# Order of squares, mean square, x transposes and gates in a Mamba-2 mixer step

## The diff under test

Four orders are changed; nothing is computed otherwise. On ScalarE the square of chunk c - 1 stands before the state copies of chunk c, and the last square directly behind the last state copies. On VectorE the taps of tile 9 stand behind the rsqrt steps and the diagonals. On TensorE the transposes of x tiles 2 to 5 wait for those four silus alone, and the last projection tile stands before the second x transposes. On ScalarE one gate goes ahead of the first half of `y_hi`, and two ahead of the second.

```diff
         def x_pair(s, par, pair, e):
 
-            pe.wait_ge(s_silu, 1 + (s + 1) * NCONV)
+            pe.wait_ge(s_silu, 1 + s * NCONV + (NCONV if e else 2 + JT // 2))
             pe.wait_ge(s_xs, 1 + s * 2 * NC + 4 * pair + 2 * e)
...
                 tile(s + 1, IN_TAIL[4])
+                tile(s + 1, IN_TAIL[5])
                 x_pair(s + 1, 1 - par, 0, 1)
-                tile(s + 1, IN_TAIL[5])
                 pe.wait_ge(s_free, 1 + (s + 2) * NPROJ)
...
             for c in range(1, NC):
                 if proj:
                     conv_in(s + 1, IN_CHUNK[c][0])
+                squares(s, par, c - 1)
                 state(s, c)
+                if c == NC - 1:
+                    squares(s, par, c)
                 if proj:
                     conv_in(s + 1, IN_CHUNK[c][1])
-                squares(s, par, c - 1)
-                if proj:
                     gate_in(s + 1, other, IN_CHUNK[c][2] - NCONV)
                     silu(s + 1, other, LATE[c])
                     silu(s + 1, other, IN_CHUNK[c][0])
-            squares(s, par, NC - 1)
...
+            if proj:
+                gate_in(s + 1, other, IN_TAIL[3] - NCONV)
             y_hi(s, par, 0)
-            if proj:
-                gate_in(s + 1, other, IN_TAIL[3] - NCONV)
-            y_hi(s, par, 1)
             if proj:
                 gate_in(s + 1, other, IN_TAIL[4] - NCONV)
                 gate_in(s + 1, other, IN_TAIL[5] - NCONV)
+            y_hi(s, par, 1)
...
-            if proj:
-                convs(s + 1, IN_TAIL[0:1])
-            else:
+            if not proj:
                 head(3)
             dve.wait_ge(s_ssq, 1 + s + 1)
...
             if proj:
+                convs(s + 1, IN_TAIL[0:1])
                 dt_b_g(s + 1, 1 - par)
```

More of the change, by code:

```diff
@@ L630, in step @@
                 silu(s + 1, other, IN_TAIL[0])
-            y_hi(s, par, 0)
             if proj:
                 gate_in(s + 1, other, IN_TAIL[3] - NCONV)
-            y_hi(s, par, 1)
+            y_hi(s, par, 0)
             if proj:
```

## The computation

```python
zxbcdt = u @ W_in.T                       # 512 -> z 1024, xBC 1152, dt 16
dt = softplus(zxbcdt[..., D_INNER + CONV_DIM:] + dt_bias)
xBC = conv_b + sum(xp[:, w:w + l, :] * conv_w[:, w] for w in range(4))
xBC = silu(xBC)                           # x, B, C
y = _chunked_ssd(x, dt, A, Bm, Cm)        # chunks of 64 positions
y = y + x * D[None, None, :, None]
y = y * silu(z)
y = y * rsqrt(mean(y * y, axis=-1) + EPS) * norm_w
return y @ W_out.T
```

## Where the time went without the edit

| what | value |
|---|---|
| median of 3 runs | 884.3 us (883.81 to 885.54) |
| the profiled execution's own time | 883.84 us |
| its span | 882.1 us |
| TensorE, matmul | 717.0 us busy, 81% |
| VectorE | 672.9 us busy, 76% |
| ScalarE | 528.6 us busy, 60% |
| GpSimd | 322.8 us busy, 37% |
| mean granted TensorE clock | 0.965 |

### Its profile

How to read it: one execution, slowest core, us unless ns; L and a number is a source line. 1 busy time by engine, 2 the same in 40 slices (tenths; PEclk the granted TensorE clock), 3 DMA queues, 4 the chain that set the end, 5 groups by cost and what they waited for, 6 DMA issues and landing times.

```text
span 882.1 us, 14865 instructions
## 1 busy us (share of the span) xinstructions
PE 717.0 (81%) x4976; PEld 417.9 (47%) x4976; DVE 672.9 (76%) x1267; ACT 528.6 (60%) x1055; POOL 322.8 (37%) x303
## 2 busy tenths in 40 slices
PE   0258788988879878889888885756699999999997
PEld 0246555664656555656656543322234444444443
DVE  5586698696785985986978799899887667875671
ACT  4665765766657756656667553345666676666651
POOL 6001042151150340431512312256776566566640
PEclk9988899999999999999999996979989999999999
DMA  9115010300301202102003033300000000010012
GB/s 341 49 20 121 1 28 1 98 2 7 95 1 43 56 2 75 28 1 89 11 1 75 5 129 109 119 1 0 1 0 1 1 1 1 1 48 1 1 66 77
DMA packets 16439, 37.67 MB, mean 43 GB/s; under 512 B 3616, under 2 KB 3808, under 8 KB 15328
## 3 DMA queue, kind: packets, MB, share of 16 engines
q1 hardware_dynamic: 16352, 36.59, 14.0%
HBM read 27.41 MB, written 9.18 MB: 41 GB/s over the span
## 4 chain that ended last, share of the span: by engine, by line
issue 35%; PE 33%; DVE 15%; POOL 11%; ACT 6%; POOLq 0%; DVEq 0%; DMA 0%; ACTq 0%
POOL late L731 7%; PE f_pQ L1284 7%; PE f_pQ L1285 7%; PE f_pD L1296 4%; PE f_pD L1297 4%; PE f_pD L1298 4%; POOL xn L723 3%; PE pA L327 1%; PE pA L329 1%; PE pA L328 1%; DVE wf L1462 1%; POOL late L745 1%; DVE acc L842 1%; DVE f_parts_b L1470 1%; DVE f_parts_a L1470 1%
## 5 line engine op out<-in xcount | busy, mean ns | idle before, releaser
L327 PE MATMUL pA<-m_xt_h,early_w_in_h 128*128 128x259 f16 x576 | 162.2, 282 | 54.5 <-DVE early_w_in_l L1038 23.5
L731 POOL TENSOR_TENSOR late<-late 128x256 f32<-128x256 f32 (+2 forms) x96 | 77.1, 803 | 284.2 <-ACT late L597 278.1
L328 PE MATMUL pA<-m_xt_l,early_w_in_h 128*128 128x259 f16 x576 | 160.5, 279 | 0.0
L329 PE MATMUL pA<-m_xt_h,early_w_in_l 128*128 128x259 f16 x576 | 160.3, 278 | 0.0
L1403 POOL TENSOR_TENSOR f_parts_a<-f_parts_a,f_parts_b 128x512 f32<-128x512 f32 x88 | 114.6, 1303 | 116.1 <-DVE f_parts_b L1470 116.1
L842 DVE SCALAR_TENSOR_TENSOR acc<-raw,conv_w,acc 128x256 f32<-128x256 f32 x216 | 102.3, 514 | 6.6 <-ACT raw L538 3.7
L1470 DVE SCALAR_TENSOR_TENSOR f_parts_a<-f_pQ,early_gsc,f_parts_a 128x512 f32<-128x512 f32 x88 | 65.8, 747 | 49.9 <-ACT f_parts_a L1330 43.7
L1330 ACT ACTIVATE f_parts_a<-f_pQ,early_gsc 128x512 f32<-128x512 f32 x88 | 60.4, 686 | 72.2 <-PE f_pQ L1285 71.6
L327 PEld LDWEIGHTS pA<-m_xt_h,early_w_in_h 128*128 128x128 f16 x576 | 57.5, 100 | 89.4 <-issue 30.3
L1284 PE MATMUL f_pQ<-early_w_in_l,early_word 128*128 128x512 f16 x176 | 71.8, 408 | 30.4 <-DVE f_parts_b L1470 14.3
L1285 PE MATMUL f_pQ<-early_w_in_l,early_word 128*128 128x512 f16 x176 | 71.3, 405 | 0.0
(11 more groups left out here) (212 smaller groups left out, 1558.2 us busy)
## 6 DMA issues: line engine op xcount, KB each, us to landing
late<-in_w_in SPq DMA_DIRECT2D x4, 1152.0 KB, 13.5
early_reused<-in_u SPq DMA_DIRECT2D x8, 512.0 KB, 5.0
seg_r<-seg_scratch SPq DMA_DIRECT2D x16, 256.0 KB, 5.2
late<-in_u SPq DMA_DIRECT2D x8, 512.0 KB, 3.7
x_scratch<-late SPq DMA_DIRECT2D x8, 512.0 KB, 2.8
out<-f_o SPq DMA_DIRECT2D x3, 1024.0 KB, 4.5
decay<-in_w_out SPq DMA_DIRECT2D x1, 2048.0 KB, 8.1
early_w_in_h<-x_scratch SPq DMA_DIRECT2D x2, 1024.0 KB, 5.8
```

Source lines behind the costliest of these rows:

```text
L327: nc.tensor.matmul(out, a_h, b_h, start=start, stop=False)
L328: nc.tensor.matmul(out, a_h, b_l, start=False, stop=False)
L329: return nc.tensor.matmul(out, a_l, b_h, start=False, stop=stop)
L731: pool.tensor_tensor(q[:, 0:m], q[:, 0:m], q[:, m:2 * m], ALU.add).then_inc(s_sum, 1)
```

## Forecast, written ahead of the run

VectorE's gapless stretch from first convolution taps to the last tile's taps was taken to set the mean square. 0.5 + 0.75 less 0.25 gave 1.0 us in each of 7 steps: 7 us, 877.3 us, range 872.5 to 882.5.

## On the chip

The edit cost 1.4% of the run time.

The changed kernel takes 896.48 us (median of 4 runs, 894.95 to 897.65) beside 884.05 us for the kernel before on the same chip. The ratio is 1.0138, with a 95% interval of 1.0119 to 1.0158: it is 12.4 us slower, where 7 us less were forecast.

The account below looks back on a forecast made before the run.

Parts of the forecast that it names:

- the last projection tile fills its wait for the x products: On TensorE in the mixer: the last projection tile would occupy the wait for the x products; no size of its own.
- with the squares earlier the sums should end before VectorE is through with the statistics, so the mean square starts at about 311.6 and the diagonal is ready 1.4 us earlier: GpSimd's sums end before VectorE's statistics; mean square at about 311.6 us, diagonal 1.4 us earlier.
- 0.25 us a step for all collisions: Deduction from the forecast gain of 1.25 us in each projecting step: about 0.25 us for collisions.
- The taps behind the diagonal: On VectorE: last tile's taps (1.53 us) fill time behind the diagonal; normalisation of y gains the idle 0.55, say 0.5 us.
- The gates: On ScalarE: two gates (0.82 us) no longer stand between copies and table load, which moves up 0.75 us a step.
- The strongest way to a loss that the prediction named: Squares delay state copies, scan and bank releases; gates give nothing: 5 us lost, 889.6 us; held unlikely, chance of slower 0.06.

## Review

### Why the prediction was wrong

The forecast was 7 us less, 1.0 us in each of seven steps; measured were 12.4 us more.

**Main cause.** TensorE's clock falls behind an idle gap that the new order makes. Before, TensorE waited three times ahead of the first scan of the next block, with work in between: 1.07 us for the x products, 0.92 us for a gate, 0.33 us for the mixing. After the change the first wait is still there, 1.28 us; the second is gone, and TensorE then stands 2.03 us in one piece for the mixing. Behind that the granted clock is 0.76 as a mean of 7 us for 1.00, a mixture of the two levels, 2.4 and 1.2 GHz. The scan, the next exponents and the second half of the output projection take 1.6 us longer.

With 11 unused matmuls a step put into this gap and a shorter one behind the mean square, the changed kernel took 883.6 us instead of 896.5: all of the loss, with the 1.28 us wait still there. With 8 of them ahead of the scan alone it took 888.1 us. One execution with the squares put back had the same 2.03 us gap in six steps, and the falling clock in three of them: those reached the end of the output projection 1.6 us later, the others did not. The Trainium skill, "TensorE: Matmul & The Clock Gate", section "What's actually happening", says that throttled is the default state and activity releases it; the trace agrees, with 0.76 behind the idle gap and 1.00 there once it was filled.

**The step that failed first: "the last projection tile fills its wait for the x products".** It was booked as a help. The tile did not fill that wait (1.28 us for 1.07), but with the gate's wait gone TensorE gets to the output projection 1.2 us earlier in the step. There it was not what the path waited for; VectorE's mixing was. Its spare time was not removed, only moved ahead of the scan. The sum had no term for what idle time costs when it lies in one piece. With the gates and the last tile moved alone, the kernel before took 889.8 us, with a gap of 2.02 us and the falling clock in four of six steps.

**The step that failed second: "with the squares earlier the sums should end before VectorE is through with the statistics, so the mean square starts at about 311.6 and the diagonal is ready 1.4 us earlier".** This is why even at full clock nothing is left of the forecast 7 us. The sums did end early, and the mean square still came 27.7 us into the step, for 27.8 before. The 1.5 us of taps that were taken out came back as longer VectorE work ahead of it: 27.7 us to the end of the statistics for 26.2. In one step nine taps took 5.39 us for 4.58, six took 3.19 for 2.45, a cast and a subtraction 1.26 for 0.71, while a product and six other taps gave back 0.7 us: in sum 1.4 us. The sum of the prediction had 0.25 us a step for all collisions. Each of the lengthened instructions reads tensors in SBUF while GpSimd adds there. Before the change such meetings lengthened mostly GpSimd's sums instead (10.3 us a step for 8.1).

With the squares alone moved ahead and the clock held up, the kernel took 891.5 us against 884.9: 6.6 us for this cost. With the squares put back the nine taps took 4.58 us again. The Trainium skill, "SBUF — State Buffer", section "SBUF: two separate sides", says that a VectorE instruction with two SBUF inputs and a GpSimd instruction that reads SBUF contend for a shared port pair, which the first takes for its whole instruction while the other is fully blocked. The sums agree: a tap takes 473 ns as the median before the change and up to 1,000 ns after it, and the tap that starts at 306.49 us, beside GpSimd's addition of 306.01 to 307.15 us, ends at 307.44 us, 0.3 us after it. The moved taps do not agree: the first starts at 322.19 us beside a GpSimd instruction of 2.16 us and takes 0.91 us, so by the trace it ends 1.0 us before that instruction does.

**The taps behind the diagonal**, the scaled identity that spreads the rsqrt, were priced at 1.53 us and the idle time filled by them at 0.55 us. Both places were right. But the diagonal was not ready 1.4 us earlier, as the forecast had it, but at 30.6 us into the step as before; and GpSimd normalises the block after next beside the taps, which took 1.95 us. So the normalisation of y starts 1.2 us later in the step, not 0.5 us earlier. In the seventh projecting step, where GpSimd normalises nothing, the taps took 1.52 us, y was normalised 0.7 us earlier and the mixing started 1.4 us earlier than before, by the mechanism of the forecast.

**The gates** were right in size within the whole change: the table load follows the copies at once and the idle time ahead of the mixing fell from 2.50 to 1.78 us. Alone they brought nothing, as the first gate now holds the copies, and VectorE, for 0.95 us. In the changed kernel their 0.7 us are set against the 1.2 us by which y is normalised later.

**The bill.** Up to the mixing the changed kernel lost 0.75 us a step: 0.4 us at full clock, and 0.3 us by the clock behind the mean square in two steps of six. Behind the mixing it lost 1.6 us, all clock. The two make 2.3 us, the measured difference in the length of a step. Six such steps are 13.8 us; 1.1 us less stand before the first of them and 1.4 us less in the seventh, and the spans of the two traces differ by 11.6 us. The strongest way to a loss that the prediction named had 889.6 us by later state copies and bank releases; TensorE's waits for the banks of the x tiles in fact fell, from 15.8 to 13.4 us in the mixer's steps. That rival had the direction right and the mechanism wrong.

**Left open.** Why the same gap of 2.03 us lets the clock fall in some steps and not in others isn't settled. The wait ahead of it does not tell them apart: with the gates and the last tile moved alone it was 0.58 us in all six steps, and the clock fell in four. It was not tried to share the gap out again with all four orders in place and no added work, nor to keep the squares from the taps with the other orders in place and the gaps filled.

### What to carry to other kernels

When TensorE is moved ahead of an engine that sets the path, its idle time is not saved but can gather in one gap; look in the trace at the granted clock behind the longest gap that the new order makes, and leave waits split between pieces of work, or put the filler there. When GpSimd's elementwise work is started earlier, look which VectorE instructions it will lie beside: here taps, a cast, a subtraction and a product of tensors in SBUF were lengthened by it, and moving the collision may cost the engine on the path what it gives to the one that has time.

### What the runs showed of the hardware

Unused matmuls on a waiting TensorE made a kernel 12.8 us faster (896.5 to 883.6 us), without a useful instruction moved. Behind a gap of 2.03 us, with one of 0.5 to 1.35 us some 4 us ahead of it, the granted clock fell from 1.00 to 0.76 as the mean of 7 us in six steps of six, and each fall cost 1.6 us; in two sister kernels with such a gap it fell in three and in four steps of six. Gaps of 1.07, 0.92 and 0.33 us within 8 us did not lower it, nor did one of 1.28 us with the long one filled. The clearest pair is around the mean square: waits of 1.40 and 0.95 us with a projection tile between them left the clock at 1.00, and one of 2.21 us in their place let it fall to 0.62 over 9 us in six steps of six. And a collision of VectorE and GpSimd is paid by either side: the same four groups of sums took 10.3 us a step beside VectorE's faster stretch of 26.2 us, and 8.1 us beside its slower one of 27.7 us.
